# First pass of an 8-core layer kernel: transposes and source loads issued ahead of stores, weight loads moved to later tiles

## The edit

SyncE issues the turn of tile 6 right after the stores of tiles 0 and 1, then the loads of x for tiles 8 and 9, then the turn of tile 7. The stores of tiles 2 to 5 follow, then the turn of tile 8, then the stores of tiles 6 and 7. From there on each tile is as before.

GpSimd issues no weight load of this group before tile 6. Chunks of W2 begin at tile 6 (chunk t - 6), Wo goes with tiles 8 to 15, the first quarter of W1 with tiles 16 to 23, and tiles 24 to 28 load a second chunk of W2. Before, tiles 0 to 7 loaded W2 and Wo, tiles 8 to 15 W2 and W1, and tiles 16 to 30 W2 alone. The number of bytes is the same.

```diff
             x_keep(0)
             x_keep(1)
+            src_turn(6)
             x_load(8)
             x_load(9)
-            x_keep(2)
-            x_keep(3)
-            src_turn(6)
-            x_keep(4)
-            x_keep(5)
             src_turn(7)
+            for t in range(2, 6):
+                x_keep(t)
+            src_turn(8)
             x_keep(6)
             x_keep(7)
             for t in range(8, T):
-                src_turn(t)
+                if t >= 9:
+                    src_turn(t)
                 x_keep(t)
                 if t < T - 2:
                     x_load(t + 2)
...
+            def w2_load(c):
+                gp.dma_start(w2_v[c][:, :], w2_d[c * P:(c + 1) * P, :]).then_inc(s_w2, 16)
+
             def w_load(t):
-                if t == 16:
+                if t == 20:
                     gp.wait_ge(s_xeo, 96)
-                if t < NFCH - 1:
-                    gp.dma_start(w2_v[t][:, :], w2_d[t * P:(t + 1) * P, :]).then_inc(s_w2, 16)
-                if t < NCH:
-                    gp.dma_start(wo_v[:, t, :], wo_d[t * P:(t + 1) * P, :]).then_inc(s_wo, 16)
-                elif t < 2 * NCH:
-                    w = t - NCH
+                w2_load(t - 6)
+                if 8 <= t < 16:
+                    w = t - 8
+                    gp.dma_start(wo_v[:, w, :], wo_d[w * P:(w + 1) * P, :]).then_inc(s_wo, 16)
+                elif 16 <= t < 24:
+                    w = t - 16
                     gp.dma_start(w1_v[0][:, w, :],
                                  w1_d[w * P:(w + 1) * P, 0:D]).then_inc(s_w1[0], 16)
+                elif 24 <= t < 29:
+                    w2_load(t + 2)
...
             for t in range(4):
                 k_sum(t)
-            for t in range(4):
-                w_load(t)
             for t in range(4, T):
                 k_sum(t)
-                w_load(t)
+                if t >= 6:
+                    w_load(t)
```

## What the kernel has to compute

```python
src = layernorm(x)
q, k, v = src @ Wq + bq, src @ Wk + bk, src @ Wv + bv      # 16 heads of 64
Q, K = elu(q) + 1, elu(k) + 1
KV = einsum('bshd,bshm->bhdm', K, v)                       # sums over all 4096 rows
Z = 1 / (einsum('bshd,bhd->bsh', Q, K.sum(axis=1)) + EPS)
o = einsum('bshd,bhdm,bsh->bshm', Q, KV, Z)
h = layer_norm(src + o @ Wo + bo, g1, be1)
x = x + layer_norm(h + gelu(h @ W1 + b1) @ W2 + b2, g2, be2)
n = layernorm(x)
out = x + n @ weight.T + pooled(n) @ disha                 # pooled: sums over groups of n
```

## Baseline

| | before |
|---|---|
| median of 3 runs | 1565.76 us (1565.57 to 1568.84) |
| profiled execution: its own time | 1569.99 us |
| span of its slowest core (core 6) | 1568.4 us |
| spans of the 8 cores | 1558.2 to 1568.4 us |
| busy on core 6: PE, DVE, ACT, POOL | 1489.7, 970.5, 518.9, 421.3 us |
| granted TensorE clock, mean per core | 0.984 to 0.987 |
| DMA, mean over the span of core 6 | 100 GB/s |

### One profiled run, no edit

One profiled execution on the slowest core, in us unless ns is written; L12 is line 12 of the kernel. 1 busy time (PEld: TensorE's weight loads), 2 busy tenths in 40 slices (PEclk: granted clock), 3 DMA queues, 4 the chain that ended last, 5 costly groups with the idle time before them and its releaser, 6 DMA issues.

```text
span 1568.4 us, 26375 instructions; the slowest of 8 cores (1558.2 to 1568.4 us)
## 1 busy us (share of the span) xinstructions
PE 1489.7 (95%) x9045; PEld 890.2 (57%) x9220; DVE 970.5 (62%) x1076; ACT 518.9 (33%) x929; POOL 421.3 (27%) x406
## 2 busy tenths in 40 slices
PE   5869999998698999999999999999999999999997
PEld 2424444443365666666666666666666666666664
DVE  4646666765625675856667675766667575766334
ACT  2424444436423232332323232332323233232221
POOL 3412332224343313222222322222221322222111
PEclk9989999999799999999999999999999999999998
DMA  9989878779572213131222213121222313222121
GB/s 200 201 195 205 175 190 188 161 165 205 112 145 81 74 58 81 52 88 48 87 49 75 78 58 86 57 75 55 81 55 68 88 48 95 48 74 55 54 68 41
DMA packets 141024, 157.52 MB, mean 100 GB/s; under 512 B 94688, under 2 KB 102880, under 8 KB 140896
## 3 DMA queue, kind: packets, MB, share of 16 engines
q1 hardware_dynamic: 120112, 123.58, 28.2%
q0 software_dynamic: 14112, 25.70, 11.6%
q10 hardware_dynamic: 6672, 6.56, 1.3%
HBM read 117.53 MB, written 41.94 MB: 102 GB/s over the span
## 4 chain that ended last, share of the span: by engine, by line
PE 86%; DMA 8%; issue 2%; DVE 2%; POOL 1%; ACT 1%; SPq 0%; DVEq 0%; ACTq 0%; POOLq 0%
PE psH L1312 27%; PE psY L1290 26%; PE psY L586 11%; PE psS L866 7%; PE psS L685 6%; PE psS L557 5%; DMA arena<-WfT 2%; DMA arena<-Wv 2%; DMA arena<-arena 1%; DMA qt_s<-arena 1%; DMA xb_s<-arena 1%; PE psH L565 1%; PE psS L773 1%; POOL arena L1164 1%; PE psY L557 1%
## 5 line engine op out<-in xcount | busy, mean ns | idle before, releaser
L1312 PE MATMUL psH<-arena 128*128 128x256 bf16 x4096 | 532.3, 273 | 1.4 <-ACT arena L763 1.4
L1290 PE MATMUL psY<-arena 128*128 128x512 bf16 x1881 | 494.8, 379 | 11.8 <-ACT arena L1218 5.1
L1218 ACT ACTIVATE arena<-psH,arena 128x256 bf16<-128x256 f32 x512 | 242.3, 473 | 757.2 <-PE psH L1312 755.3
L1312 PEld LDWEIGHTS psH<-arena 128*128 128x128 bf16 x4096 | 401.4, 98 | 145.3 <-issue 1.6
L1290 PEld LDWEIGHTS psY<-arena 128*128 128x128 bf16 x2000 | 195.6, 98 | 133.5 <-issue 7.0
L586 PE MATMUL psY<-arena 128*128 128x512 bf16 x917 | 210.1, 381 | 18.2 <-DMA arena<-arena 16.1
L794 DVE RECIPROCAL arena<-arena 128x512 f32<-128x512 f32 x56 | 187.4, 3346 | 52.8 <-ACT arena L784 52.8
L586 PEld LDWEIGHTS psY<-arena 128*128 128x128 bf16 x944 | 91.3, 98 | 122.5 <-issue 19.3
L694 DVE TENSOR_TENSOR arena<-psS,arena 128x512 f32<-128x512 f32 x60 | 41.3, 688 | 148.5 <-PE psS L685 148.2
L734 POOL TENSOR_TENSOR arena<-arena 128x1024 f32<-128x1024 f32 x32 | 69.0, 2156 | 237.6 <-ACT arena L730 237.6
L328 POOL TENSOR_TENSOR arena<-arena 128x1024 f32<-128x1024 f32 x31 | 71.6, 2309 | 216.2 <-DVE arena L492 215.8
(11 more groups left out here) (131 smaller groups left out, 1353.5 us busy)
## 6 DMA issues: line engine op xcount, KB each, us to landing
arena<-x SPq DMA_DIRECT2D x64, 512.0 KB, 5.8
arena<-W POOLq DMA_DIRECT2D x64, 256.0 KB, 5.8
xb_s<-arena SPq DMA_DIRECT2D x32, 512.0 KB, 5.7
arena<-xb_s SPq DMA_DIRECT2D x32, 512.0 KB, 3.3
out<-arena SPq DMA_DIRECT2D x31, 512.0 KB, 2.9
arena<-qt_s SPq DMA_DIRECT2D x16, 512.0 KB, 3.8
qt_s<-arena ACTq DMA_DIRECT2D x24, 256.0 KB, 7.4
arena<-WfT SPq DMA_DIRECT2D x16, 256.0 KB, 3.2
```

The lines of the kernel that those rows point to most:

```text
L1218: sc.activation(h_buf(n)[:, :], hbank[n % 2], AF.Gelu, bias=b1c[:, c:c + 1]).then_inc(b_g, 1)
L1290: ii = te.matmul(ybank[k], h_buf(n)[:, (k // 2) * P:(k // 2 + 1) * P], w2_v[c][:, (k % 2) * HALF:(k % 2 + 1) * HALF], start=(c == 0), stop ...
L1312: ii = te.matmul(hbank[n % 2], w1_v[c // NCH][:, w, (c % NCH) * P:(c % NCH + 1) * P], x1T[i % 2][:, w, :], start=(w == 0), stop=(w == NCH ...
```

## Measured

The kernel now needs 1.2% less time.

The change makes the kernel 1.0 to 1.2% faster. The first comparison gave 1547.76 us against 1565.66 us, a ratio of 0.988 with a 95% interval of 0.9863 to 0.9897. A second one, later, gave 1549.76 us against 1565.43 us, a ratio of 0.990 with an interval of 0.9886 to 0.9914. By the medians the gain is 17.9 and 15.7 us; the two intervals overlap. In some executions cores run part of their span at a lower granted clock and take 15 us or more longer; medians are of all executions, but readings rest on those at full clock.

A forecast was written before the change was run, and what follows sets the result against it. TensorE was taken as the limit in nearly all of the first pass, except 80 to 100 us, where DMA is full. 16.05 plus 1.4 us gives 17.5, less 2; forecast 1550.5 us, 15.3 under 1565.76, range 1547 to 1558 us.

The forecast's parts named there:

- The stall: First pass, tile 6: TensorE's 16.05 us wait for the transpose goes, plus 1.4 us from 16 slow matmuls; 17.5 us in all.
- The amount given back: Tiles 6 to 8: stores beside them, a late transpose of tile 7 or 8 or x load cost 1 to 3 us; 2 taken off.
- The split between the two parts: Before tile 6: reorder issues its transpose at about 59 us instead of 70, spread frees about 25 us; either covers much of 16 us.
- The denser later tiles: Tiles 16 to 28: twice the weight loads; DMA share from 280 us rises from 0.77 to about 0.88, nothing lost.
- The strongest contrary case: Tiles 16 to 28: each transpose late by 1.5 us or so, thirteen times, ending near 1569 us; chance of slower 0.03.
- The number of loads: Before the stall: the spread removes 14 weight loads of 256 KB, 3.7 MB, about 25 us of full DMA.

## Looking back

### Why the prediction was nearly right, and where it failed

The main cause of the gain is that weight loads of 256 KB no longer fill the DMA queues ahead of the first DMA transpose of the pass, that of tile 6. With the weight loads spread and the order of SyncE left as it was, the kernel took 1549.74 us against 1566.18 us, and in a second comparison 1549.28 against 1565.43; that is the whole gain. The transpose of tile 6 needed 22.6 us from issue to landing before and 5.3 us after.

The prediction's forecast was a gain of 15.3 us, in a range of 1547 to 1558 us. The step that failed is the term for what late transposes would bring back.

- The stall. The prediction took out one wait of TensorE of 16.05 us and 1.4 us of slow matmuls behind it, 17.5 us in all. Right: on no core does TensorE wait for the transpose of tile 6 any more, the 16 matmuls take 3.62 us instead of 5.04, and the first pass ends 17.2 us earlier by the median of the cores.
- The amount given back. The prediction took off 2 us for late transposes of tiles 7 and 8 or a late load of x, landed at 1550.5 us, and had 1547 us as its lower bound. (17.5 less 2 is 15.5; it forecast 15.3.) This term was mis-sized: it measured nothing at tiles 7 and 8. The transposes of the stretch from 50 to 120 us landed in 3.0 to 9.0 us on the slowest core, and TensorE waited for none of them; the only wait for a transpose that is left, at the end of the pass, is 1.3 us on one core and 0.8 us on two. The first median, 1547.76 us, is a gain of 17.9 us; by its ratio of 0.988 the gain is 18.8 us, which puts the time at 1546.9 us, just below the range. In the repeat the gain was 15.7 us, close to the 15.3 us forecast, so 2 us lie within what two comparisons of these kernels differ by, and that the repeat came so close is no proof of the term.
- The split between the two parts. The prediction said that either part alone covers much of the 16 us. For the spread that was right. It counted the order as 11 us, the time by which the transpose is issued earlier. With the new order alone the transpose is issued at 59.26 us on the slowest core and still takes 23.5 us to land: it lands 10 us earlier than before, at 82.8 us, but TensorE asks for it at 77. For the typical core that was nearly right: the median span of the cores at full clock fell by 8.5 us, and by 10.5 us with only the transpose of tile 6 moved. For the kernel's time, which is the slowest core's, it failed. There TensorE waited 5.11 us at tile 6 and 5.82 us again later, VectorE 19.91 us for a load of x, and the executions at full clock took 1563.5 us against 1566.1, a gain of 2.6 us where 11 were counted. What the prediction left out is that the same backlog delays the transfers issued behind that transpose.
- The denser later tiles. The prediction held that tiles 16 to 28 have room for twice the weights. Right: the DMA share rose to 0.87 and 0.97 of a stretch, and TensorE was busy 40.00 us of 40. The strongest contrary case, that the denser loads make the transposes come late by 1.5 us on each of thirteen tiles, did not occur.
- Even spacing matters, not only lateness. With SyncE's new order and the loads of tiles 0 to 6, 14 of them, issued in one batch when the sum of tile 6 was done, the kernel took 1564.6 us against 1565.43, no gain: on its slowest core the transpose issued at 91.24 us needed 24.4 us, TensorE waited 13.3 us for two transposes, and its granted clock fell to 0.87 and 0.89 in the stretches around them.
- The number of loads. The prediction counted 14 weight loads out of the time before the stall, 25 us of full DMA. It was 12. SyncE came to the transpose at 70.15 us, when GpSimd had issued the loads of tiles 0 to 4; those of tile 5 followed while the transpose was under way, and those of tile 6 after the stall had ended at 92.99 us. The loads of W2 on GpSimd before the change (start us, us of issuing):

```profile
77.98 0.57 POOL L335 DMA_DIRECT2D arena<-W  x1
...
104.64 0.57 POOL L335 DMA_DIRECT2D arena<-W  x1
```

From 40 to 120 us the queue of GpSimd's loads took 56.4% of full DMA before and 30.4% after, on the slowest core of each, 21 us less. The mis-count had no effect on the forecast, since the transpose landed 13 us before TensorE asked for it.

The transposes come from SyncE and the weight loads from GpSimd, two separate queues, and still the loads delay the transposes. The Trainium skill, "Trainium Kernel Development and Optimization", section "Key Constraints", says that transfers issued from the SP, ACT and POOL queues all run on the same 16 DMA engines and interleave. By that rule a backlog of GpSimd's loads delays SyncE's transfers too, and the runs agree: with SyncE's new order in both, the same transpose took 23.5 us with the backlog and 5.3 us without it.

### What to carry to other kernels

Weights that are first needed hundreds of microseconds later should be issued at a steady rate, a little per tile, and not in a batch, even where they come from another engine's queue than the urgent transfers: here 12 loads of 256 KB close together around 50 to 80 us, or 14 in one batch at 88 us, cost 14 to 18 us of kernel time each. Before reordering a queue, read how long its urgent transfer takes from issue to landing, and compare it with the same transfer in a quiet stretch. If that time is long, moving the issue forward only brings back part of the wait, and on the slowest core least; the queues have to be emptied first. Read such a change on every core: here the order alone gave the typical core 8.5 us and the kernel 2.6.

### What the runs showed of the hardware

Issuing a DMA transpose holds up SyncE itself when the queues are full: it took 1.2 to 1.4 us at best, 10.25 us at tile 6 before the change, up to 15.50 us with the new order alone, and 17.4 to 18.8 us at tile 7 with only the transpose of tile 6 moved, each time keeping the stores and loads behind it from being issued.

The kernels with the transpose of tile 6 issued early but the weight loads at their old places often had pairs of cores at a reduced granted clock, 0.81, for part of the span, which added 25 to 30 us to those cores, in one execution 53 us: 3 of 8 executions with all of SyncE's new order and 10 of 11 with only the transpose of tile 6 moved. The kernel before showed it in 2 of 32 executions; the whole change, the spread alone and the late batch in none of 28. Counted are the executions in which every core's mean clock stayed above 0.95; in some both pairs of a die had it. Two cores of one execution, with only the transpose of tile 6 moved, show it at different places. Core 7, two stretches (busy us with the number of instructions for PE, PEld, DVE, ACT, POOL, then the granted clock, DMA share, GB/s):

```profile
120.00:260.00 140.00, 140.00 (x607) 61.59 (x606) 75.94 (x95) 51.87 (x87) 33.97 (x30) 0.82 0.73 161
260.00:300.00 40.00, 40.00 (x211) 19.11 (x210) 28.50 (x35) 17.85 (x31) 11.55 (x8) 1.00 0.65 147
```

Core 2, the granted clock in 40 equal slices of its span, in tenths:

```profile
PEclk9999999999788889999999999999999999999999
```

On core 7 TensorE is busy all the time with 607 matmuls in 140 us, where core 2 has 728, and the clock is back to full from 260 us on; on core 2 it falls at some 400 us and is back by 600. Why it comes, why on two cores at once, and whether the stalls of the first pass bring it on, was not found out. The Trainium skill, "TensorE: Matmul & The Clock Gate", section "Seeing it yourself", tells of a current limiter that takes a whole die to 13/16 of the clock, 0.81, once three of its cores run dense matmuls, for as long as the load lasts. The level agrees with the 0.82 of core 7, but the rest does not: in this execution two of a die's four cores had it at a time, it ended while the matmuls went on, and with the whole change all eight cores ran their matmuls at a mean clock of 0.99.
